# Four token tiles of eight transposed by DMA instead of TensorE in a transformer layer on eight cores

## The diff under test

Token tiles 0 to 3 are no longer transposed on TensorE: SyncE issues two transposing transfers for each (128 x 1024 float16, 256 KB) from the normalised tile straight into `X1`, and ScalarE's copies of these tiles go. Four buffers instead of two hold the normalised tiles, two for tiles 0 to 3 and two for tiles 4 to 7; the weight slots change places for that. GpSimd starts adding biases only when all four transposed tiles have landed, and loads the last two places of the second weight set after four bias transfers instead of six. The denominators of the last three attention units sum four 512-column slices on TensorE (four matmuls into one bank) without the fold on VectorE, and are placed one step later. The order of some sums on VectorE changes in the output projection and at the first feed-forward slice, and the last plain products go through tiles 0 and 1 half by half.

```diff
 NS, NCK = 8, 8
+UD = NU - 3
 CA = 6
...
     r_last = rall[:, ru(NT - 1, 0):ru(NT - 1, 0) + 2, :].rearrange("p a c -> p (a c)")
-    xbf = [at(f"xbf{i}", [128, D], F16, 64 + 4 * i) for i in range(2)]
+    ND = 4
+    xbf = [at(f"xbf{i}", [128, D], F16, o) for i, o in enumerate((156, 160, 64, 68))]
+
+    def xb(t):
+        return xbf[t % 2 if t < ND else 2 + t % 2]
+
     X1 = {n: at(f"x{n}", [128, 8, B], F16, o) for n, o in
...
-    SLOT_KB = ((128, 132, 136, 140, 144, 148, 152), (156, 160, 24, 28, 60, 64, 68))
+    SLOT_KB = ((128, 132, 136, 140, 144, 156, 160), (148, 152, 24, 28, 60, 64, 68))
     ws0 = [[at(f"wa{s}{k}", [128, 2, 8, 128], F16, o) for k, o in enumerate(SLOT_KB[s])] for s in range(2)]
...
     PAIRS = ((0, 1), (2, 3)), ((4, 5), (6, 7))
+    L_SEQ = ((0, 0), (1, 0), (0, 1), (1, 1)) + tuple((t, dh) for t in range(2, NT - 1) for dh in range(2))
...
             e.wait_ge(q_cp, min(u + 4, NU))
-            e.wait_ge(dfold, u + 1)
             if u == NU - 1:
...
                 e.wait_ge(lnd_s, u)
-            T.matmul(den_bank(u), ones.ap(), foldD[u % 2].ap(), start=True, stop=True).then_inc(den_mm, 1)
+            if u < UD:
+                e.wait_ge(dfold, u + 1)
+                T.matmul(den_bank(u), ones.ap(), foldD[u % 2].ap(), start=True, stop=True).then_inc(den_mm, 1)
+            else:
+                e.wait_ge(dadd, 3 * u + 3)
+                for i in range(4):
+                    mm = T.matmul(den_bank(u), ones.ap(), sumD[:, i * B:(i + 1) * B], start=i == 0, stop=i == 3)
+                mm.then_inc(den_mm, 1)
...
                     q_proj(u + 3, 2 * t, 2 * t + 2)
-                if u and t == 2:
+                if u and t == (3 if u > UD else 2):
                     den(u - 1)
...
             e.wait_ge(x_bf, t + 1)
-            if t:
-                e.wait_ge(x1ev, 2 * t)
+            if t > ND:
+                e.wait_ge(x1ev, 2 * (t - ND))
             else:
...
             for dc in range(DC):
-                mm = T.transpose(PTB[:, dc * 128:(dc + 1) * 128], xbf[t % 2][:, dc * 128:(dc + 1) * 128], idn.ap())
+                mm = T.transpose(PTB[:, dc * 128:(dc + 1) * 128], xb(t)[:, dc * 128:(dc + 1) * 128], idn.ap())
                 if dc % 8 == 7:
...
                 wo_tile(4, 1)
-                transposes(0)
-        transposes(1)
         for t in (5, 6, 7):
             wo_tile(t, 0)
-            if t > 5:
+            if t > 6:
                 transposes(2 * t - 9)
             wo_tile(t, 1)
-            transposes(2 * t - 8)
+            if t > 5:
+                transposes(2 * t - 8)
...
                 if q == 0:
-                    e.wait_ge(x1ev, 2 * NT)
+                    e.wait_ge(x1ev, 2 * (NT - ND))
                 elif q == 1:
...
             if q == 0 and p in (1, 2):
-                e.wait_ge(x1ev, NT)
+                for t in range(ND):
+                    e.wait_ge(d_xt[t], 32)
             if q == 0 and p in SUM_OFB:
...
-        for t in range(NT - 1):
-            for dh in range(2):
-                i = 2 * t + dh
-                if i >= 2:
-                    e.wait_ge(f2_add, F2_PLAIN + i - 1)
-                else:
-                    e.wait_ge(f1_add, add_val(2 * NS - 1, ("11", "12")[dh]))
-                if t == 4 and dh == 0:
-                    e.wait_ge(gelu, 16 * NS - 2)
-                plain(PT[2 + dh], t, dh * 1024, 2)
+        for i, (t, dh) in enumerate(L_SEQ):
+            if i >= 2:
+                e.wait_ge(f2_add, F2_PLAIN + i - 1)
+            else:
+                e.wait_ge(f1_add, add_val(2 * NS - 1, ("11", "12")[i]))
+            if t == 4 and dh == 0:
+                e.wait_ge(gelu, 16 * NS - 2)
+            plain(PT[2 + i % 2], t, dh * 1024, 2)
         for qn in range(4):
...
                 SC.activation(p_tile(t, 0, 2), PT[t % 2].ap(), AF.Exp, scale=SCALE).then_inc(expd, 1)
-                if u and t == 4:
+                if u and t == (5 if u > UD else 4):
                     den_ln(e, u - 1)
...
         r_norm(0)
-        evac(0)
         r_norm(1)
-        evac(1)
         ln_rstd(2)
         ln_rstd(3)
-        evac(2)
         ln_rstd(4)
         r_norm(2)
-        evac(3)
         ln_rstd(5)
...
             if n == 2 and u:
-                e.wait_ge(dfold, u)
+                e.wait_ge(*((dfold, u) if u <= UD else (den_mm, u)))
             DV.tensor_add(sumD.ap() if n == 2 else accD.ap(), a, b).then_inc(dadd, 1)
...
                 add(u - 1, 2, accD.ap(), P[3].ap(), 8 * u)
-                fold(u - 1)
+                if u <= UD:
+                    fold(u - 1)
             if u + 1 < NU:
...
         add(NU - 1, 2, accD.ap(), P[3].ap(), 8 * NU)
-        fold(NU - 1)
...
             shift(t)
-            if t >= 2:
-                e.wait_ge(x_tr, 2 * (t - 1))
-            DV.tensor_scalar(xbf[t % 2].ap().rearrange("p (a c) -> p a c", c=1024), rt(t), mv[:, t, 0:1],
+            if 2 <= t < ND:
+                e.wait_ge(d_xt[t - 2], 32)
+            if t >= ND + 2:
+                e.wait_ge(x_tr, 2 * (t - ND - 1))
+            DV.tensor_scalar(xb(t).ap().rearrange("p (a c) -> p a c", c=1024), rt(t), mv[:, t, 0:1],
                              rstd[:, t:t + 1], ALU.subtract, ALU.mult).then_inc(x_bf, 1)
...
         a_sum(0, 1)
+        o_add(0, 2)
         normalise(NU - 1)
-        o_add(0, 2)
         a_sum(0, 2)
...
         o_sum(1, 2)
+        o_add(1, 7)
         o_stats(0, 4, (2, 3))
-        o_add(1, 7)
         o_add(2, 2)
...
         f1_sum(0, "11")
-        e.wait_ge(x1ev, 2 * NT)
+        e.wait_ge(x1ev, 2 * (NT - ND))
+        for t in range(ND):
+            e.wait_ge(d_xt[t], 32)
         x_sum(1)
...
         w_sum(2, 2)
-        w_sum(2, 3)
-        w_sum(2, 4)
         for ns in range(NS):
...
             for n in range(1, 4):
+                if ns == 0 and n == 3:
+                    w_sum(2, 3)
                 d_sum(ns, n)
...
                 f2_sum(ns, k, p)
+                if ns == 0 and i == 2:
+                    w_sum(2, 4)
                 if i == 0:
...
                     w_sum(4 * ns + 4, (i - 17) // 2)
-        for t in range(NT - 1):
-            for dh in range(2):
-                i = F2_PLAIN + 2 * t + dh
-                half = rp(t, dh)
-                e.wait_ge(f2_mm, i + 1)
-                e.wait_ge(f2_add, F2_PLAIN)
-                DV.tensor_add(half, half, PT[2 + dh].ap()).then_inc(f2_add, 1)
-                e.wait_ge(f2_add, i + 1)
-                stats(t, 2 * dh)
-                stats(t, 2 * dh + 1)
-                if t and dh == 0:
-                    shift(NT + t - 1)
-            aggr(NT + t)
+        for i, (t, dh) in enumerate(L_SEQ):
+            half = rp(t, dh)
+            e.wait_ge(f2_mm, F2_PLAIN + i + 1)
+            e.wait_ge(f2_add, F2_PLAIN)
+            DV.tensor_add(half, half, PT[2 + i % 2].ap()).then_inc(f2_add, 1)
+            e.wait_ge(f2_add, F2_PLAIN + i + 1)
+            stats(t, 2 * dh)
+            stats(t, 2 * dh + 1)
+            if (t, dh) == (1, 1):
+                shift(NT)
+            elif t > 1 and dh == 0:
+                shift(NT + t - 1)
+            if dh:
+                aggr(NT + t)
         t, k = NT - 1, 2 * NT - 1
...
         load(0, 3)
-        e.wait_ge(wo_mm, o_val(2, 6))
+        e.wait_ge(wo_mm, o_val(2, 4))
         e.wait_ge(osum, 14)
...
         load(1, 1)
+        for t in range(ND):
+            e.wait_ge(d_xt[t], 32)
         for t in range(NT):
-            if t == NT - 2:
+            if t == NT // 2:
                 e.wait_ge(wo_mm, len(O_SEQ))
...
             residual(t, 0)
+        for t in range(ND):
+            e.wait_ge(x_bf, t + 1)
+            for k in range(2):
+                SY.dma_start_transpose(out=X1[f"{k + 1}1"][:, :, t * 128:(t + 1) * 128],
+                                       in_=xb(t)[:, k * 1024:(k + 1) * 1024]).then_inc(d_xt[t], 16)
         for t in range(NT):
...
```

More of the change, by code:

```diff
@@ L202, in build_program @@
     x_tr, x1ev, r1n = sem("x_tr"), sem("x1ev"), sem("r1n")
+    d_xt = [sem(f"d_xt{t}") for t in range(ND)]
     f1_mm, gelu, f2_mm, f2_add = sem("f1_mm"), sem("gelu"), sem("f2_mm"), sem("f2_add")
@@ L733, in evac @@
             for k in range(2):
-                e.wait_ge(x_tr, 2 * t + k + 1)
+                e.wait_ge(x_tr, 2 * (t - ND) + k + 1)
                 SC.activation(X1[f"{k + 1}{t // 4 + 1}"][:, :, t % 4 * 128:(t % 4 + 1) * 128],
```

## The program it belongs to

```python
def layer(x):                       # x [4, 2048, 2048] float32
    Q, K, V = x @ W_q, x @ W_k, x @ W_v     # 16 query heads, 4 K/V heads, head size 128
    Q, K = rope(Q), rope(K)
    a = softmax(Q @ K.T / sqrt(128)) @ V    # not causal, 2048 keys
    x = layernorm(x + a @ W_o)
    h = gelu(x.astype(f16) @ W0.T + bias0)  # 8192 hidden units
    return layernorm(x + (h.astype(f16) @ W1.T + bias1))
```

## Where the time went without the edit

| what | value |
|---|---|
| time, median of 3 runs | 1373.82 us (1372.09 to 1476.01) |
| the profiled execution: its time / its span | 1373.09 us / 1371.3 us |
| spans of the eight cores | 1365.9 to 1371.3 us |
| TensorE matmul busy | 1343.2 us (98%) |
| VectorE busy | 971.4 us (71%) |
| ScalarE busy | 506.4 us (37%) |
| GpSimd busy | 111.9 us (8%) |
| chain that ended last | TensorE 89%, DMA 5%, VectorE 3% |

### Its profile

One profiled execution on the slowest core, in us unless ns is written; L12 is line 12 of the kernel. 1 busy time (PEld: TensorE's weight loads), 2 busy tenths in 40 slices (PEclk: granted clock), 3 DMA queues, 4 the chain that ended last, 5 costly groups with the idle time before them and its releaser, 6 DMA issues.

```text
span 1371.3 us, 19154 instructions; the slowest of 8 cores (1365.9 to 1371.3 us)
## 1 busy us (share of the span) xinstructions
PE 1343.2 (98%) x6424; PEld 620.4 (45%) x6424; DVE 971.4 (71%) x929; ACT 506.4 (37%) x618; POOL 111.9 (8%) x206
## 2 busy tenths in 40 slices
PE   7999999999999899999999999999999999999997
PEld 4365444444444344544444444444444444444443
DVE  0287899999999997658748739649569378477266
ACT  1012888898989502741031130130220220310333
POOL 5000000000000100210100000100100101000000
PEclk9999999999999999999999999999999999999999
DMA  9975354221210974795654644554653735636434
GB/s 144 168 136 94 68 88 75 47 44 28 44 32 25 213 154 86 150 170 93 108 92 78 107 78 77 93 92 69 101 93 65 117 65 97 103 63 107 81 95 179
DMA packets 40398, 130.80 MB, mean 95 GB/s; under 512 B 5104, under 2 KB 9712, under 8 KB 39792
## 3 DMA queue, kind: packets, MB, share of 16 engines
q0 software_dynamic: 29856, 106.97, 47.5%
q1 hardware_dynamic: 10448, 22.62, 5.1%
HBM read 215.55 MB, written 8.39 MB: 163 GB/s over the span
## 4 chain that ended last, share of the span: by engine, by line
PE 89%; DMA 5%; DVE 3%; issue 1%; ACT 1%; POOL 1%; DVEq 0%; SPq 0%; ACTq 0%; POOLq 0%
PE ps L592 27%; PE ps L624 25%; PE ps L412 8%; PE ps L432 7%; PE ps L468 7%; PE ps L509 5%; PE ps L656 3%; DMA ww_sb<-ww 3%; PE ps L520 2%; PE ps L398 2%; PE ps L403 2%; DMA wa<-w 1%; PE ps L331 1%; PE ps L334 1%; DVE accD L996 1%
## 5 line engine op out<-in xcount | busy, mean ns | idle before, releaser
L718 ACT ACTIVATE P<-ps 128x1024 bf16<-128x1024 f32 x256 | 261.0, 1024 | 34.5 <-PE ps L432 28.4
L1252 DVE TENSOR_TENSOR rall<-rall,ps 128x1024 f32<-128x1024 f32 x196 | 238.8, 1219 | 45.4 <-PE ps L624 36.1
L592 PE MATMUL ps<-x,wa 128*128 128x512 f16 x1024 | 227.4, 379 | 0.0
L782 ACT ACTIVATE tmp<-ps 128x1024 f32<-128x1024 f32 x48 | 49.1, 1022 | 469.5 <-PE ps L592 469.4
L624 PE MATMUL ps<-wb,d 128*128 128x512 f16 x896 | 207.1, 379 | 0.0
L1237 DVE TENSOR_TENSOR tmp<-ps,tmp 128x1024 f32<-128x1024 f32 x48 | 58.8, 1224 | 187.2 <-PE ps L592 187.0
L592 PE MATMUL ps<-xt,wa 128*128 128x512 f16 x768 | 172.7, 382 | 2.3 <-DVE wa L1088 2.3
L624 PE MATMUL ps<-wb,ds 128*128 128x512 f16 x672 | 156.5, 379 | 1.0 <-DVE ds L1229 0.9
L592 PEld LDWEIGHTS ps<-x,wa 128*128 128x128 f16 x1024 | 100.2, 98 | 120.3
L432 PE MATMUL ps<-qr,kv 128*128 128x512 bf16 x512 | 152.1, 379 | 1.1 <-ACT P L718 0.5
L468 PE MATMUL ps<-P,kv 128*128 128x512 bf16 x512 | 152.2, 379 | 0.5 <-ACT P L718 0.5
(11 more groups left out here) (147 smaller groups left out, 1192.5 us busy)
## 6 DMA issues: line engine op xcount, KB each, us to landing
wa<-w POOLq DMA_DIRECT2D x64, 512.0 KB, 8.3
wb<-w POOLq DMA_DIRECT2D x64, 512.0 KB, 6.3
wqs<-wq POOLq DMA_DIRECT2D x16, 512.0 KB, 6.9
wo<-woq POOLq DMA_DIRECT2D x16, 512.0 KB, 11.8
rall<-xn SPq DMA_DIRECT2D x16, 512.0 KB, 10.1
rall<-b1f POOLq DMA_DIRECT2D x8, 1024.0 KB, 10.3
out<-rall SPq DMA_DIRECT2D x14, 512.0 KB, 2.7
xo<-xT POOLq DMA_DIRECT2D x8, 512.0 KB, 61.3
```

Of the source, the lines that this page charges most:

```text
L592: mm = T.matmul(ps[:, a * B:(a + 1) * B], ws0[s][WA[p]][:, a, c, :], X1[OPB[p]][:, c, :], start=first and c == 0, stop=c == 7, skip_group_ ...
L718: SC.activation(p_tile(t, 0, 2), PT[t % 2].ap(), AF.Exp, scale=SCALE).then_inc(expd, 1)
L1252: DV.tensor_tensor(dst, dst, ps_of(p, k).ap().rearrange("p (a c) -> p a c", c=B), ADD).then_inc(f2_add, 1)
```

## On the chip

New time over old: 1.0061, so slower.

The changed kernel takes 1381.51 us (median of 5 runs) where the kernel before takes 1373.82 us on the same chip: 1.0061 times as long, 95% interval 1.0048 to 1.0075. It is slower by 0.6%, some 8 us. The ratio compares the executions in which neither half of the chip ran at a lowered clock, three of the changed kernel and four of the kernel before. The profiled execution took 1381.4 us, its slowest core has a span of 1379.5 us.

A forecast was written before the change was run, and what follows sets the result against it. The prediction took TensorE to bound the kernel where the change acts. Gains of about 10 us less 2 us of new waits made 8 us net, so 1365.5 us, with 1359 to 1378 us as the range.

The forecast's parts named there:

- Transposes off TensorE: Before the first feed-forward product: sixteen transposes per token tile hold TensorE 0.9 us; removing those of four tiles gains 3.6 us.
- Denominators without the fold: Two denominators waiting for the fold idle TensorE 2.6 us; the unfolded sum takes three more matmuls each, 1.3 us gained.
- VectorE's new order: Output projection: the new order of VectorE's sums should take away TensorE's waits there, 1.1 us.
- A transposing transfer costs about 2.6 us and all eight end in time: From 543 us on, before the first feed-forward product: eight take 21 us by size and end near 564 us.
- Loading after four biases instead of six: Weight sum at 597.93 us: removes its 2.3 us wait and the slowness of sixteen matmuls behind it, 4.0 us gained.
- New waits from the bunched biases: Biases now start behind the transposing transfers and weight loads queue behind 1 MB pieces: 2 us given back.
- TensorE bounds the kernel where the change acts: Output projection and first feed-forward slice: TensorE works almost without a gap, so what leaves its stream shortens the end.
- The strongest way to a slower kernel: Fixed cost of 6 us or so per transposing transfer: eight end near 591 us, TensorE waits some 21 us, about 1386 us.
- The reordered last products: Last products at the kernel's end: their new order may give half a microsecond.

## Afterwards

### Why the prediction was wrong

The prediction was 1365.5 us with 1359 to 1378 us as the range, faster by 8 us; the kernel took 1381.5 us, slower by 8 us (1.0061 times before, interval 1.0048 to 1.0075). That is within 2%, as was thought likely, but outside the range and in the other direction.

The main cause of the slower time is the backlog of bias transfers. The change lets GpSimd start them only when all four transposed tiles have landed, at 562 us instead of 544 us. Two of the eight had left before 561 us; now all eight stand behind 562 us. Eight transfers of 1 MB and the weight loads among and behind them then fill the DMA engines until the load of the third weight set, the first of the second feed-forward product, lands at 622 us (share 1.03 to 1.09 in every stretch read from 568 to 628 us, 168 to 219 GB/s), and TensorE waits twice for weights, 6.9 and 8.2 us, where it waited once, 2.3 us. Two runs carry this from two sides. The kernel before with nothing added but this delay took 1382.8 us (1.0069 times before), with one such wait of 11.1 us; the changed kernel without the bias transfers took 1363.0 us (0.9928), with neither wait.

Step by step:

- **Transposes off TensorE, 3.6 us.** Right. The first feed-forward product starts 4.98 us earlier, and four transposes of 0.89 us are 3.56 us of it.
- **Denominators without the fold, 1.3 us, and VectorE's new order, 1.1 us.** Too high in sum for what shows on this path: the product that follows where the first removed transpose stood starts 1.4 us earlier than that transpose did (541.80 against 543.21 us). Both kinds of wait are gone, but three further matmuls per denominator take part of it back: the last denominator holds TensorE 0.87 us (471.68 to 472.55 us) instead of 0.22 us (472.54 to 472.76 us).
- **A transposing transfer costs about 2.6 us and all eight end in time.** Right for the eight together, 21.9 us where 21 us was forecast; one alone lands 4.3 us after issue (median), as several overlap. The last lands at 561.8 us where 564 us was forecast, and TensorE does not wait for them.
- **Loading after four biases instead of six takes both the wait of 2.3 us and the slow matmuls behind it, 4.0 us together.** This is the step that failed. The load is indeed issued 11.6 us earlier (569.2 us), but four biases issued at once stand right ahead of it; it takes 26.8 us instead of 15.6 us and lands at 596.0 us, as before (596.5 us). TensorE, which comes 5 us sooner, waits 6.9 us, and the sixteen matmuls behind the wait still take 5.3 us until the next product starts (5.1 us before, 3.45 us where the clock is full). The count of biases ahead of a load was taken for its delay, without asking when they had been issued.
- **New waits from the bunched biases, 2 us.** Of the right kind, and mis-sized: the stage from the first feed-forward product to the first product with the weights of the second one grew by 14.8 us, of which 12.7 us are longer waits and 1.8 us a second group of sixteen matmuls at a lower clock (5.2 us instead of 3.45 us). The prediction gives no working for its 2 us. The profile of the kernel before already held the price: it moves 2.2 MB from 544 to 562 us, an estimated 10 us of work at the 210 GB/s that the profile shows when the engines are full, and all of it had to go behind 562 us. This term and the one above were forecast as 2.0 us gained together and came out as 14.8 us lost: 16.8 us, where the time as a whole missed by 16.0 us.
- **TensorE bounds the kernel where the change acts.** True until its first wait begins at 590.6 us; behind it the landing of the weights decides, so TensorE's 5 us bought nothing. The kernel before with the delay alone begins this stage 4.8 us later than the changed kernel and ends it at the same time (633.1 and 633.6 us), though held up by one load instead of two.
- **The strongest way to a slower kernel, a transposing transfer with a fixed cost of 6 us.** Not what happened. A long wait for transposed tiles came only when the biases were let run beside the transposes: TensorE then waited 30.3 us for the transposed tiles and the kernel took 1395.3 us. So neither place of the biases is free: ahead of the transposes they hold these up, behind them they hold the weights up.
- **The reordered last products, half a microsecond.** Right in kind, larger in size: the tail from the first plain product to the end is 1.8 us shorter (64.0 us against 65.8 us), and its one wait for a weight load, 0.8 us, is gone. No run has this piece of the change alone.

Of the gains, 6.8 us show in the changed kernel: 5.0 us up to the first feed-forward product and 1.8 us in the tail, where the terms for them add up to 6.5 us. (All terms add up to 10.5 us, which the prediction rounds to 10.) The other 4.0 us, the late load, were not gained. Without the bias transfers the changed kernel is 10.0 us faster than before; that it equals the sum proves little, since the wait before the change also stood behind biases. What failed is what it cost to move the biases.

Loading the second weight set ahead of all biases took the first wait away and made the second 22.2 us, 1386.7 us in all; so this order is no cure. That run also started the biases 7.4 us later, so it does not set the order apart from the start of the backlog; that the volume counts is shown by the run without the bias transfers.

### What to carry to other kernels

When a change holds back transfers, add up the bytes that have to pass before the next load that an engine waits for, divide by the rate of a stretch in which the DMA share is full, and count from the new start; if this ends later than the engine comes, time saved on the engine before it is worth nothing. Read the landing time of a load, not its place in the program. And a wait that looks like caution (the biases behind the transposes) should be tried before it is called the fault: taken away alone, it cost another 14 us.

The sum gives the earliest landing, not the landing itself. Here four biases and the two loads of the second set, 5.2 MB at 210 GB/s from 562 us, make an estimated 587 us, and the load landed at 596 us: the rate was only 88 GB/s from 562 to 569 us, and two more biases were issued before it landed.

### What the runs showed of the hardware

- A transposing transfer of 128 x 1024 float16 from on-chip memory to on-chip memory lands in 4.3 us (median), eight in a row in 21.9 us, with two weight loads of 512 KB beside them. With bias transfers running beside them, SyncE's sequencer was held 20.49 us by each of two issues, and the longest transfer took 44.4 us to land.
- After a wait of TensorE of 6.9 us the granted clock of the next 5.3 us was 0.64 of full speed on average (matmuls of 631 ns beside those of 379 ns), so parts of it ran at the lower of the two levels, 1.2 and 2.4 GHz; after the wait of 8.2 us it was 0.65, and then 1.00 again. Before the change it was 0.67 behind a wait of 2.3 us. Without the waits it stayed at 1.00. Behind the wait of 11.1 us in the kernel before with late biases the sixteen matmuls took 5.9 us until the next product started. Behind the wait of 22.2 us, with the loads ahead of all biases, they took 5.3 us. Against the 3.45 us at full clock each such wait cost 1.7 to 2.5 us more than its own length.
